# Self-attention's high and low output parts placed sooner, and the last loop's result and second products reordered, in a three-stage transformer kernel

## The chip, the cores and the metric

The kernel runs on one core of a Trainium2 chip. The metric is the device time of one execution in microseconds, the median of several runs.

## What is computed

The reference is a transformer block on `x` (64 batches of 256 tokens, width 256) followed by an attention layer whose keys come from a context of 77 tokens per batch.

```python
h1 = _ln(x, ln1_g, ln1_b)
x = _attn(h1, h1, a1_wq, a1_wk, a1_wv, a1_wo, a1_bo, d_q1, d_k1, d_v1, d_w1) + x
h2 = _ln(x, ln2_g, ln2_b)
x = _attn(h2, context, a2_wq, a2_wk, a2_wv, a2_wo, a2_bo, d_q2, d_k2, d_v2, d_w2) + x
h3 = _ln(x, ln3_g, ln3_b)
hg = h3 @ ff_w1 + ff_b1
a, g = jnp.split(hg, 2, axis=-1)
x = a * jax.nn.gelu(g, approximate=False) @ ff_w2 + ff_b2 + x
...
attended = _attention(norm_F_L, norm_X, norm_X, scale)
h = jax.nn.gelu(attended @ fc1_w.T + fc1_b, approximate=False)
cross_attended = h @ fc2_w.T + fc2_b
norm_cross = _layernorm(cross_attended, norm3_w, norm3_b)
self_attended = _attention(norm_cross, norm_cross, norm_cross, scale)
skip_connect = cross_attended + gamma1 * self_attended
return norm_F_L + gamma2 * skip_connect
```

`_attn` has 16 heads of width 16; it rounds q, k, v and the softmax weights to 8 bits before they are multiplied. `norm_F_L` is the normed result of the block, `norm_X` the normed context.

## The kernel before

It has three stages, each a loop written out in full, with semaphores set by hand. Every engine has its own list of work per step (`emit`), and the order in `emit` is the order on that engine; a step `t` works on several batches at once, so that each engine has work of different ages.

**Self-attention** (`self_attention`, prefix `a_` in the trace) takes one batch a step, 64 steps with some at both ends. For batch `t` TensorE makes scores in eight units of two heads (`scores`, L330) into one pair of PSUM banks, so unit u + 1 waits until ScalarE's exponential of unit u (`exp`, L527, written to `a_e`) has read them. GpSimd folds the exponentials, TensorE sums them (L346), VectorE takes reciprocals (L710), GpSimd splits these into three 16-bit parts (`split_reciprocals`, `a_r_split`, L788). A step later TensorE spreads them over the tokens (`spread`, L357) unit by unit, and VectorE multiplies and rounds (`quantise`, L715, eight a step). `weigh_base` (L366) opens the accumulation of the output in `a_o_ps`, `weigh` (L377) adds to it. One step after that ScalarE takes the output's high 16-bit part (`high_o`, L537) and VectorE the low one (`low_o`, L725); TensorE projects both (`project_o`). `weigh_base` of the next batch writes the same bank, so it waits for `low_o`:

```python
def weigh_base(t, j):
    hold(pe, s["o_lo_out"], t)
```

ScalarE also rounds q and k to 8 bits and widens them again (`round_q` L543, `round_k` L555, `widen_q` L549, `widen_k` L562). `quantise` of unit u waits for `spread` of unit u, and `spread` of unit u for `quantise` of unit u - 2.

**Cross-attention** follows; the change leaves it alone.

**The last loop** (`streamed_layers`, prefix `ff_`) takes two batches a step, 32 steps and five more that drain. Each step has eight slots `f`. In each slot TensorE runs `first(t, f)`, twelve matmuls of 512 columns (`ff_g_ps`, `ff_a_ps`); ScalarE makes the gate, VectorE the product and its low part (`product` L2027, `low` L2034). In the odd slots stand the second products of the step before, `second(t - 1, i)`, 24 matmuls each (`ff_out_ps`); VectorE adds the residual after every two (`residual`, L2046), and the second of these waits for products 2 and 3. The layers behind run beside this: at slot 1 `result(t - 4)` (L1847) makes the last product in the banks `ff_turn_ps`, and `result_of` (L2175) adds it on VectorE to `ff_z_wide`, which goes out by DMA; at slot 2 the normed context `cz` is turned (`turn_context`, L1755), then z3 (`turn_z3`, L1745) into the same banks:

```python
def turn_z3(p):
    pe.wait_ge(s["z3_wide_out"], p + 1)
    hold(pe, s["zt_lo_out"], KT * min(p + 3, S))
    hold(pe, s["result_out"], PB * max(p - 1, 0))
```

`variance4` (L2117 to L2127, four operations) needs the hidden layer; GpSimd raises it to the power -1/2 (`ff_rstd`, L2296), `factors4` (L2133 to L2142) uses that at slot 2, GpSimd splits the factors, and they are turned, multiplied to scores, and exponentiated. In the draining steps there is no `first`; the first of them (t = 32) still has the second products.

## Time and profile before

| | us |
|---|---|
| median of three runs | 3089.22 |
| lowest, highest | 3088.31, 3089.75 |
| the profiled execution | 3090.32 |
| its span | 3088.5 |
| TensorE busy | 2923.1 (95%) |
| VectorE busy | 2491.2 (81%) |
| ScalarE busy | 2040.1 (66%) |
| GpSimd busy | 1618.2 (52%) |

The span runs from the first to the last instruction; the execution has some 1.8 us more. TensorE's matmuls are pipelined and their ends are modelled, so its busy share is no measure of how near its peak it runs. The page's slices show the granted clock at 0.9 or more of full speed nearly throughout, less between the stages and at the end. Self-attention ends near 1080 us, cross-attention near 1800.

### The profile page before, as it was taken

What the parts mean: (1) busy time and instruction counts of PE and PEld (TensorE: products, weight loads), DVE (VectorE), ACT (ScalarE), POOL (GpSimd) and SP (SyncE); (2) the same over time, 40 slices, a digit from 0 to 9 for tenths busy, and PEclk for the clock granted to TensorE, in tenths of its full rate; (3) what the DMA queues carried; (4) which work ended last, traced back from release to release, by engine and by line L of the source; (5) the groups of instructions that cost most, each with busy time, mean ns of one, the idle gap of its engine ahead of it and who ended that gap; (6) DMA issues with size and microseconds to landing.
All of it is one profiled execution on the core that took longest, in us unless ns stands there. A gap on an engine that the chain in (4) does not pass through costs nothing. (4 is left out here: it accounts for less than half of the span.)

```text
span 3088.5 us, 86891 instructions
## 1 busy us (share of the span) xinstructions
PE 2923.1 (95%) x32844; PEld 2059.4 (67%) x32844; DVE 2491.2 (81%) x5061; ACT 2040.1 (66%) x3749; POOL 1618.2 (52%) x1966
## 2 busy tenths in 40 slices
PE   7999999999999689999999799999999999999995
PEld 4666666666666478878888556666666666666663
DVE  5999999999999678888888667777777777777764
ACT  6888888888888366777776445555555555555553
POOL 6777777777777456676666423333333333333222
PEclk9999999999999799999999899999999999999996
DMA  2111111011110131212121200000000000000000
GB/s 87 36 36 37 36 36 36 31 35 36 36 36 30 37 91 57 65 57 65 61 62 57 76 18 26 33 32 33 32 33 33 33 33 27 31 32 24 19 17 28
DMA packets 92230, 125.09 MB, mean 41 GB/s; under 512 B 32173, under 2 KB 42152, under 8 KB 91432
## 3 DMA queue, kind: packets, MB, share of 16 engines
q1 hardware_dynamic: 91816, 119.54, 11.9%
q8 instruction: 264, 4.33, 0.6%
q14 instruction: 150, 1.23, 0.1%
HBM read 69.12 MB, written 50.33 MB: 39 GB/s over the span
## 5 line engine op out<-in xcount | busy, mean ns | idle before, releaser
L527 ACT ACTIVATE a_e<-a_scores_ps,pre_mul_score 128x1024 f32<-128x1024 f32 x512 | 575.4, 1124 | 141.9 <-PE a_scores_ps L330 141.7
L715 DVE TENSOR_TENSOR a_p<-a_e,a_spread_ps 128x1024 uint8<-128x1024 f32 x512 | 597.9, 1211 | 84.4 <-PE a_spread_ps L357 84.4
L793 POOL TENSOR_TENSOR a_folded<-a_e 128x512 f32<-128x512 f32 x384 | 480.5, 1274 | 78.1 <-DVE a_z L703 53.6
L1969 ACT ACTIVATE ff_gate<-ff_g_ps,last_bias_g 128x512 f32<-128x512 f32 x256 | 175.7, 686 | 316.3 <-PE ff_g_ps L141 312.1
L2027 DVE SCALAR_TENSOR_TENSOR ff_u<-ff_a_ps,last_bias_a,ff_gate 128x512 f32<-128x512 f32 x256 | 190.5, 744 | 200.8 <-PE ff_a_ps L141 119.0
L1261 ACT ACTIVATE a_e<-a_scores_ps,pre_mul_score 128x512 f32<-128x512 f32 x320 | 214.8, 691 | 150.8 <-PE a_scores_ps L1133 145.7
L141 PE MATMUL ff_out_ps<-last_w_hi,ff_u_lo 128*128 128x256 f16 x1024 | 280.3, 274 | 0.0
L141 PE MATMUL ff_out_ps<-last_w_lo,ff_u_hi 128*128 128x256 f16 x1024 | 280.3, 274 | 0.0
L141 PE MATMUL ff_out_ps<-last_w_hi,ff_u_hi 128*128 128x256 f16 x1024 | 280.3, 274 | 0.0
L2309 POOL TENSOR_TENSOR ff_rstd<-ff_var_eps,last_half_power 128x4 f32<-128x4 f32 x32 | 32.3, 1008 | 450.5 <-DVE ff_part_total L2156 351.6
L1396 DVE TENSOR_TENSOR a_p<-a_e,a_spread_ps 128x512 uint8<-128x512 f32 x320 | 214.0, 687 | 30.7 <-PE a_spread_ps L1182 30.4
L330 PE MATMUL a_scores_ps<-a_q,a_k 32*128 32x256 f16 x2048 | 201.6, 274 | 20.2 <-ACT a_e L527 10.8
L2034 DVE SCALAR_TENSOR_TENSOR ff_u_lo<-ff_u,ff_u_hi 128x512 f16<-128x512 f32 x256 | 212.2, 829 | 0.0
L1890 ACT ACTIVATE ff_u_hi<-ff_u 128x512 f16<-128x512 f32 x256 | 159.3, 622 | 73.9 <-DVE ff_u L2027 73.9
L141 PE MATMUL ff_g_ps<-ff_zt_hi,last_w_hi 128*128 128x512 f16 x512 | 195.1, 381 | 1.5 <-DVE ff_zt_lo L2041 1.5
L141 PE MATMUL ff_g_ps<-ff_zt_hi,last_w_lo 128*128 128x512 f16 x512 | 194.6, 380 | 0.0
L141 PE MATMUL ff_a_ps<-ff_zt_hi,last_w_hi 128*128 128x512 f16 x512 | 194.5, 380 | 0.0
L141 PE MATMUL ff_g_ps<-ff_zt_lo,last_w_hi 128*128 128x512 f16 x512 | 194.5, 380 | 0.0
L141 PE MATMUL ff_a_ps<-ff_zt_lo,last_w_hi 128*128 128x512 f16 x512 | 194.3, 380 | 0.0
L141 PE MATMUL ff_a_ps<-ff_zt_hi,last_w_lo 128*128 128x512 f16 x512 | 194.3, 379 | 0.0
L1541 POOL TENSOR_TENSOR a_k_blocks<-a_k,pre_head_mask 128x616 f16<-128x616 f16 x128 | 152.6, 1213 | 69.1 <-ACT a_k L1309 69.1
L357 PE MATMUL a_spread_ps<-a_r_split,a_spread_sel 128*128 128x128 bf16 x2048 | 181.4, 222 | 3.0 <-DVE a_p L715 2.0
(323 smaller groups left out, 8600.3 us busy)
## 6 DMA issues: line engine op xcount, KB each, us to landing
a_xs<-x_dram SPq DMA_DIRECT2D x64, 256.0 KB, 2.8
x<-a_y SPq DMA_DIRECT2D x64, 256.0 KB, 2.6
a_x_ring<-x SPq DMA_DIRECT2D x64, 256.0 KB, 2.7
x<-a_x_ring SPq DMA_DIRECT2D x64, 256.0 KB, 2.8
last_x<-x SPq DMA_DIRECT2D x32, 512.0 KB, 3.6
out_dram<-ff_z_wide SPq DMA_DIRECT2D x32, 512.0 KB, 2.8
a_ctx<-ctx_turned_dram SPq DMA_DIRECT2D x64, 77.0 KB, 2.6
ff_ctx<-ctx_dram SPq DMA_DIRECT2D x32, 154.0 KB
```

What stands on the lines that cost most here:

```text
L141: ins = nc.tensor.matmul(out, s, m, start=start and i == 0, stop=stop and i == len(terms) - 1)
L330: ins = nc.tensor.matmul(scores_ps[:, hh, tt, :], k16[rows, j % 2, par, m, tt * P:(tt + 1) * P], q16[rows, j % 2, m, :], start=True, stop= ...
L357: ins = nc.tensor.matmul(spread_ps[u % 2][:, hh, half * QH:(half + 1) * QH], spread_sel[:, HU * u + hh, half, :], r_split[:, j % 2, :], st ...
L527: nc.scalar.activation(e[:, j % 2, u], scores_ps, ACT.Exp, scale=score_mul[:, 0:1]).then_inc(s["exp_out"], 1)
L715: nc.vector.tensor_tensor(p_bytes[u], e[:, j % 2, u], spread_ps[u % 2][:].unsqueeze(2).to_broadcast([P, HU, TT, N]), ALU.mult).then_inc(s[ ...
L793: nc.gpsimd.tensor_tensor(folded[:, u], e[:, j % 2, u, :, 0], e[:, j % 2, u, :, 1], ALU.add).then_inc(s["fold_out"], 1)
L1261: nc.scalar.activation(e[:, j % 2, u], scores_ps[u % SBANKS][:], ACT.Exp, scale=score_mul[:, 0:1]).then_inc(s["exp_out"], 1)
L1396: nc.vector.tensor_tensor(p_bytes[u], e[:, j % 2, u], spread_ps[(Q * j + u) % 2][:], ALU.mult).then_inc(s["p16_out"], 1)
L1890: nc.scalar.activation(u_hi[:, t % 2, f], u[:, f % 2], ACT.Copy, scale=SC / (SZ * SW)).then_inc(s["u_hi_out"], 1)
L1969: nc.scalar.activation(gate[:, f % 2], g_ps[f % 2][:], ACT.Gelu, bias=bias_g[:, f:f + 1], scale=1.0 / (SZ * SW)).then_inc(s["gate_out"], 1)
L2027: nc.vector.scalar_tensor_tensor(out=u[:, f % 2], in0=a_ps[f % 2][:], scalar=bias_a[:, f:f + 1], in1=gate[:, f % 2], op0=ALU.add, op1=ALU. ...
L2034: nc.vector.scalar_tensor_tensor(out=u_lo[:, t % 2, f], in0=u[:, f % 2], scalar=SC / (SZ * SW), in1=u_hi[:, t % 2, f], op0=ALU.mult, op1=A ...
```

## The change

It moves work within the lists of four places and changes no instruction. On ScalarE, self-attention's `high_o` goes ahead of the rounding of k and the fifth exponential. On VectorE, `low_o` goes ahead of the third quantise. In the last loop, TensorE's second products stand two by two in slots 1 and 5 in steps without `first`, and VectorE's `result_of` goes ahead of `variance4`. Self-attention's two moves hold in all steps; the two by two holds in one step alone.

```diff
@@ -580,12 +580,12 @@
                         round_q(t + 1, j + 1)
                     if cur:
                         exp(t, j, 3)
-                    if prep:
-                        round_k(t + 1, j + 1)
-                    if cur:
-                        exp(t, j, 4)
                     if done:
                         high_o(t - 2, j - 2)
+                    if prep:
+                        round_k(t + 1, j + 1)
+                    if cur:
+                        exp(t, j, 4)
                     if prep:
                         widen_q(t + 1, j + 1)
                     if cur:
@@ -755,10 +755,10 @@
                     if quant:
                         quantise(t - 1, j - 1, 0)
                         quantise(t - 1, j - 1, 1)
-                        quantise(t - 1, j - 1, 2)
                     if done:
                         low_o(t - 2, j - 2)
                     if quant:
+                        quantise(t - 1, j - 1, 2)
                         quantise(t - 1, j - 1, 3)
                     if turned:
                         low_z(t + 2, j + 2)
@@ -1869,8 +1869,11 @@
                                 turn_probs4(t - 3)
                             if near:
                                 turn_probs(t - 2)
-                        if f % 2 == 1 and done:
+                        if cur and f % 2 == 1 and done:
                             second(t - 1, f // 2)
+                        if not cur and f in (1, 5) and done:
+                            second(t - 1, f // 2)
+                            second(t - 1, f // 2 + 1)
                         if f == 1 and far:
                             result(t - 4)
                         if f == 3 and mid:
@@ -2199,10 +2202,10 @@
                             if near:
                                 normalise3(t - 2)
                         if f == 1:
+                            if far:
+                                result_of(t - 4)
                             if mid:
                                 variance4(t - 3)
-                            if far:
-                                result_of(t - 4)
                         if f == 2 and mid:
                             factors4(t - 3)
                         if f == 2 and near:
```

ScalarE in a step of self-attention, before, from the rounding of q to the sixth exponential (`a_e` is an exponential, `a_k` k rounded, `a_o_hi` the high part, the second `a_q` q widened):

```order
L543 ACTIVATE a_q<-a_proj_ps,pre_share_q,pre_mul_q 128x256 x2
L527 ACTIVATE a_e<-a_scores_ps,pre_mul_score 128x1024
L555 ACTIVATE a_k<-a_proj_ps,pre_share_k,pre_mul_k 128x256 x2
L527 ACTIVATE a_e<-a_scores_ps,pre_mul_score 128x1024
L537 ACTIVATE a_o_hi<-a_o_ps 128x512
L549 ACTIVATE a_q<-a_q 128x512
L527 ACTIVATE a_e<-a_scores_ps,pre_mul_score 128x1024
```

The same stretch with the change:

```order
L543 ACTIVATE a_q<-a_proj_ps,pre_share_q,pre_mul_q 128x256 x2
L527 ACTIVATE a_e<-a_scores_ps,pre_mul_score 128x1024
L537 ACTIVATE a_o_hi<-a_o_ps 128x512
L555 ACTIVATE a_k<-a_proj_ps,pre_share_k,pre_mul_k 128x256 x2
L527 ACTIVATE a_e<-a_scores_ps,pre_mul_score 128x1024
L549 ACTIVATE a_q<-a_q 128x512
L527 ACTIVATE a_e<-a_scores_ps,pre_mul_score 128x1024
```

The high part has moved past k's two roundings and one exponential.

VectorE in a step of self-attention, before, from the reciprocals (the five `a_p` are two quantise operations of the older batch and the first three of the newer one, `a_zt_lo` is z's low part, `a_v` v rounded):

```order
L710 RECIPROCAL a_recip<-a_sums_ps 128x128
L715 TENSOR_TENSOR a_p<-a_e,a_spread_ps 128x1024 x5
L725 SCALAR_TENSOR_TENSOR a_o_lo<-a_o_ps,a_o_hi 128x512
L715 TENSOR_TENSOR a_p<-a_e,a_spread_ps 128x1024
L720 TENSOR_TENSOR a_zt_lo<-a_proj_ps,a_zt_hi 128x512
L731 SCALAR_TENSOR_TENSOR a_v<-a_proj_ps,pre_mul_v,pre_share_v 128x512
```

With the change:

```order
L710 RECIPROCAL a_recip<-a_sums_ps 128x128
L715 TENSOR_TENSOR a_p<-a_e,a_spread_ps 128x1024 x4
L725 SCALAR_TENSOR_TENSOR a_o_lo<-a_o_ps,a_o_hi 128x512
L715 TENSOR_TENSOR a_p<-a_e,a_spread_ps 128x1024 x2
L720 TENSOR_TENSOR a_zt_lo<-a_proj_ps,a_zt_hi 128x512
L731 SCALAR_TENSOR_TENSOR a_v<-a_proj_ps,pre_mul_v,pre_share_v 128x512
```

The low part has moved past one quantise.

VectorE at slot 1 of the last loop, before, from the low part of slot 0 to `factors4` (`ff_outer`, `ff_forms` and the two `ff_var` are the variance, `ff_z_wide` is `result_of`):

```order
L2034 SCALAR_TENSOR_TENSOR ff_u_lo<-ff_u,ff_u_hi 128x512
L2117 TENSOR_TENSOR ff_outer<-ff_h 128x100
L2121 TENSOR_TENSOR ff_forms<-ff_outer,last_quad 128x100
L2125 TENSOR_REDUCE ff_var<-ff_forms 128x4
L2127 TENSOR_SCALAR ff_var<-ff_var 128x4
L2175 SCALAR_TENSOR_TENSOR ff_z_wide<-ff_turn_ps,ff_inv_total,ff_z_wide 128x256 x4
L2027 SCALAR_TENSOR_TENSOR ff_u<-ff_a_ps,last_bias_a,ff_gate 128x512
```

With the change (lines there stand three further down):

```order
L2037 SCALAR_TENSOR_TENSOR ff_u_lo<-ff_u,ff_u_hi 128x512
L2178 SCALAR_TENSOR_TENSOR ff_z_wide<-ff_turn_ps,ff_inv_total,ff_z_wide 128x256 x4
L2120 TENSOR_TENSOR ff_outer<-ff_h 128x100
L2124 TENSOR_TENSOR ff_forms<-ff_outer,last_quad 128x100
L2128 TENSOR_REDUCE ff_var<-ff_forms 128x4
L2130 TENSOR_SCALAR ff_var<-ff_var 128x4
L2030 SCALAR_TENSOR_TENSOR ff_u<-ff_a_ps,last_bias_a,ff_gate 128x512
```

`result_of` and the variance have changed places.

## Rows read from the trace of the kernel before

**Rows 1.** Waits of TensorE, last loop: who waited for whom, us in total, times, longest.

```profile
PE ff_turn_ps L1745 <- DVE ff_z_wide L2175: 14.7, 28, 0.6
```

**Rows 2.** Timeline, TensorE, last loop: start us, us, instruction [idle before <- who ended it].

```profile
1836.88 0.43 PE L1755 MATMUL ff_small_ps<-last_ident,ff_cz 77*128 77x77 f32 x4
1837.15 1.04 PE L1745 MATMUL ff_turn_ps<-last_ident,ff_z_wide 128*128 128x128 f32 x8
...
2422.38 0.60 PE L1847 MATMUL ff_turn_ps<-last_back_b,ff_au_all 128*128 128x256 f16 x4
2425.41 0.43 PE L1755 MATMUL ff_small_ps<-last_ident,ff_cz 77*128 77x77 f32 x4
2426.37 1.06 PE L1745 MATMUL ff_turn_ps<-last_ident,ff_z_wide 128*128 128x128 f32 x8 [0.53 <-DVE ff_z_wide L2175]
```

**Rows 3.** Timeline, VectorE, the same step of the last loop.

```profile
2422.17 1.49 DVE L2034 SCALAR_TENSOR_TENSOR ff_u_lo<-ff_u,ff_u_hi 128x512 f16<-128x512 f32 x1
2423.58 0.25 DVE L2117 TENSOR_TENSOR ff_outer<-ff_h 128x100 f32<-128x100 f32 x1
...
2424.57 1.66 DVE L2175 SCALAR_TENSOR_TENSOR ff_z_wide<-ff_turn_ps,ff_inv_total,ff_z_wide 128x256 f32<-128x256 f32 x4
...
2427.40 0.18 DVE L2133 TENSOR_TENSOR ff_u<-ff_h,ff_rstd 128x20 f32<-128x20 f32 x1
```

**Rows 4.** Windows, second products 1 and 2 of t = 32: engines' busy us, PEclk, DMA.

```profile
core 0: us, PE busy (x) PEld busy (x) DVE busy (x) ACT busy (x) POOL busy (x), PEclk, DMA share, GB/s
3018.48:3023.69 5.21, 5.21 (x26) 3.45 (x26) 0.73 (x2) 0.17 (x1) 0.04 (x1) 0.50 0.01 3
3026.19:3028.81 2.62, 2.62 (x29) 2.35 (x26) 1.33 (x5) 1.84 (x9) 0.00 (x0) 1.00 0.01 3
```

**Rows 5.** Timeline, TensorE, the same step, the turn of the context.

```profile
3012.15 0.48 PE L1755 MATMUL ff_small_ps<-last_ident,ff_cz 77*128 77x77 f32 x4 [2.25 <-DVE ff_cz L2082]
```

**Rows 6.** Timeline, VectorE, the step after it, t = 33.

```profile
3040.56 1.22 DVE L2121 TENSOR_TENSOR ff_forms<-ff_outer,last_quad 128x100 f32<-128x100 f32 x1
```

**Rows 7.** Timeline, GpSimd, t = 34: the power behind the variance.

```profile
3062.57 1.01 POOL L2296 TENSOR_TENSOR ff_rstd<-ff_var,last_half_power 128x4 f32<-128x4 f32 x1 [8.62 <-DVE ff_var L2127]
```

**Rows 8.** Timeline, ScalarE, a step of self-attention.

```profile
511.97 1.03 ACT L555 ACTIVATE a_k<-a_proj_ps,pre_share_k,pre_mul_k 128x256 int8<-128x256 f32 x2
...
512.87 1.14 ACT L527 ACTIVATE a_e<-a_scores_ps,pre_mul_score 128x1024 f32<-128x1024 f32 x1
...
513.87 0.63 ACT L537 ACTIVATE a_o_hi<-a_o_ps 128x512 f16<-128x512 f32 x1
...
514.35 0.67 ACT L549 ACTIVATE a_q<-a_q 128x512 f16<-128x512 int8 x1
```

**Rows 9.** Timeline, VectorE, the same step.

```profile
511.38 3.49 DVE L715 TENSOR_TENSOR a_p<-a_e,a_spread_ps 128x1024 uint8<-128x1024 f32 x3 [1.15 <-PE a_spread_ps L357]
...
514.78 0.69 DVE L725 SCALAR_TENSOR_TENSOR a_o_lo<-a_o_ps,a_o_hi 128x512 f16<-128x512 f32 x1
...
515.38 1.22 DVE L715 TENSOR_TENSOR a_p<-a_e,a_spread_ps 128x1024 uint8<-128x1024 f32 x1
```

**Rows 10.** Timeline, TensorE, matmuls (PE) and weight loads (PEld), the same step.

```profile
510.95 0.62 PE L357 MATMUL a_spread_ps<-a_r_split,a_spread_sel 128*128 128x128 bf16 x8
...
514.07 0.39 PE L330 MATMUL a_scores_ps<-a_q,a_k 32*128 32x256 f16 x4
...
514.88 0.39 PE L357 MATMUL a_spread_ps<-a_r_split,a_spread_sel 128*128 128x128 bf16 x4
...
515.52 0.33 PEld L366 LDWEIGHTS a_o_ps<-pre_minus_base,a_v_flat 128*128 128x128 f16 x4 [0.42 <-DVE a_o_lo L725]
515.52 0.61 PE L366 MATMUL a_o_ps<-pre_minus_base,a_v_flat 128*128 128x256 f16 x4 [0.25 <-DVE a_o_lo L725]
```

**Rows 11.** Timeline, GpSimd, the same step: the split's last operation.

```profile
510.46 0.42 POOL L788 TENSOR_TENSOR a_r_split<-a_rest_a,a_piece_b 128x128 bf16<-128x128 f32 x1
```

**Rows 12.** Timeline, TensorE, the last `weigh_base` of self-attention.

```profile
1053.79 1.03 PE L366 MATMUL a_o_ps<-pre_minus_base,a_v_flat 128*128 128x256 f16 x4 [1.12 <-DVE a_o_lo L725]
```

More of the change, by code:

```diff
@@ L582, in emit @@
                         exp(t, j, 3)
+                    if done:
+                        high_o(t - 2, j - 2)
                     if prep:
@@ L586, in emit @@
                         exp(t, j, 4)
-                    if done:
-                        high_o(t - 2, j - 2)
                     if prep:
```

## The prediction

> **What bounds the kernel.** I read the page first, then the waits, then one steady step of each layer by the timeline, engine by engine. The page shows TensorE busy for 95% of 3088.5 us. So only a wait that ends last on TensorE is worth anything, and three such places are touched.
>
> In the last loop the list of waits names a single cause on TensorE between 1900 and 2990 us: in 28 steps the turn of z3 waits for VectorE's `ff_z_wide`, that is for `result_of` [rows 1]. In the step shown, TensorE starts the turn of the context at 2425.41 and the turn of z3 at 2426.37, 0.96 later. In the early step that has no `result_of` yet, the same two are 0.27 apart (1836.88 and 1837.15) [rows 2]. So a step loses 0.69 us there. VectorE shows why: `low` starts at 2422.17, then the variance runs from 2423.58 to 2424.57, and only then the four operations of `result_of`, 1.66 us [rows 3]. Their input was there: TensorE's `result` started at 2422.38 and took 0.60, done by 2422.98 [rows 2].
>
> In self-attention the step is about 15.7 us. TensorE waits in it for `low_o` before `weigh_base`: 0.42 us by the weight load, 0.25 by the matmul [rows 10]. VectorE does three quantise operations in a row from 511.38, `low_o` at 514.78 and the fourth quantise at 515.38 [rows 9]. ScalarE rounds k (from 511.97), does the fifth exponential (512.87) and then `high_o` (513.87), with no gap [rows 8]. But the first quantise had waited 1.15 us for a spread [rows 9]. GpSimd's `r_split` ends at 510.46 + 0.42 = 510.88 and that spread starts at 510.95 [rows 11, 10]. So there is a second ring, VectorE, GpSimd's split, spread, quantise, whose length the change leaves alone.
>
> The end of the program is a chain of small steps at a low clock, where TensorE idles between them.
>
> **The change, part by part.**
>
> 1. *`result_of` ahead of the variance, steady steps.* It can start when `low` ends, at 2423.58, and ends at 2423.58 + 1.66 = 2425.24. TensorE would come to the turn of z3 at 2425.41 + 0.27 = 2425.68 [rows 2, 3]. The wait goes, with 0.4 to spare. Late next is the variance: it ends at 2425.24 + 0.99 = 2426.2, GpSimd's power takes 1.01 (the row of it is from the end, same shape) [rows 7], so 2427.3, and the `factors4` that needs it stands at 2427.40 [rows 3]. It just fits. Nothing is added on any engine, so 28 x 0.69 = **-19.3 us**. Bounds: the idle column gives 14.7 in all [rows 1]; the other end is 20, if the start of the next matmuls closes up too. I take 19.3, since starts are measured on both sides. The Trainium skill (Perfetto Trace Analysis, Tensor Engine Instruction) says that the profiler works out a matmul's end from its size and does not observe it. By that rule the distance of starts is the measure, and rows 2 agree (0.69 a step against 0.53 in the idle column); by the idle column the sum would be 4.6 us smaller.
>
> 2. *Second products two by two.* This happens in one step, the first without `first`. Before, product 1 follows the turns at the lower of the two clock levels: 5.21 us at a granted clock of 0.50, against 2.62 at 1.00 for the same 24 matmuls [rows 4]. Now it stands ahead of `result`, before the 2.25 us in which TensorE waits for `cz` [rows 5], and runs warm, mostly inside that wait. `result` itself comes 2.6 later, and `result_of` now waits for it with the variance queued behind; that is paid from the same wait. Product 3 moves ahead of the turned probabilities, so the last residual and its statistics start sooner. Against it: with product 1 gone from the middle, product 2 finds the clock low, and up to 2.6 comes back. Least gain 5.21 - 2.62 = 2.6, most 5.21 + 2.62 = 7.8. I take 5.21 + 1.6 (the turns that product 3 overtakes, twelve matmuls: eight of that shape take 1.06 [rows 2]) - 2.6 = **-4.2**.
>
> 3. *`result_of` first in the steps after it.* In the next step the turn of z3 waits for `result_of` behind a variance in which one product takes 1.22 us, while GpSimd's multiplication runs [rows 6]; in all 2 us of variance leave the path, but the other branch (variance, power, factors) is then later and meets it at the scores: I take **-1.4**, between 0 and -2.0. The Trainium skill (GPSIMD Engine Reference, Specifications) says that GpSimd shares SBUF interfaces with VectorE and contends with VectorE instructions of two SBUF inputs. Row 3040.56 has two such inputs and agrees; `result_of` has one, the other is PSUM, so by that rule it would not be stretched in the variance's place, and if it were, this term would be about 1 us smaller. In the step after that there is no turn of z3, and the variance is itself the path: the power of 1.01 that ran under `result_of` [rows 7] now stands behind both, **+1.0**.
>
> 4. *`high_o` and `low_o` sooner, steady steps.* `high_o` holds ScalarE from 513.87 to 514.35, 0.48 [rows 8]. Put ahead of k's rounding it makes the fifth exponential 0.48 later. That one is awaited: it ends at 512.87 + 1.14 = 514.01, and TensorE's next scores start at 514.07, because they need its bank [rows 8, 10]. So scores, the turn of z and the fourth spread are all 0.48 later. In return `low_o` is ready long before, and the wait at `weigh_base` goes: 0.25 at least, 0.42 at most. I take 0.41, by the weight load, which heads the group. Net 0.07 slower in each of some 60 steps: **+4.2**. Bounds per step: 0.48 - 0.25 = +0.23, and below 0.06 only if ScalarE's delay meets slack that I don't see: 0 as an end, or a gain of the whole 0.42 x 60 (a rival below). The fourth quantise needs the fourth spread: 0.43 from a spread's start to its quantise (510.95 to 511.38), so 514.88 + 0.48 + 0.43 = 515.79 instead of 515.38 [rows 9, 10], 0.4 late on VectorE, and z's low part, v's rounding and two more quantise operations queue behind it. I cost that at nothing: the second ring has become shorter than the first, and the delay sits in the wait of 1.15 as a later start of the whole VectorE step. If that cover is gone it costs 0.4 a step.
>
> 5. *The same, last three steps of self-attention.* Here ScalarE has room, so only the gain is left: the wait of 1.12 before the last `weigh_base` [rows 12], about as much one step earlier, and 0.4 before that: **-2.4**, between 0 and -3.
>
> No DMA moves, and SP's order is the same; the stores at the end follow their results.
>
> Sum: -19.3 - 4.2 - 1.4 + 1.0 + 4.2 - 2.4 = **-22.1**. The profiled execution took 3090.3 (a span of 3088.5 and 1.8 around it), 1.1 more than the median of the runs, so 3068.2 becomes **3067.1** beside 3089.2.
>
> **The rivals.**
>
> A. *Self-attention gains.* The wait at `weigh_base` is the bound and the later exponential finds slack: another -4.2 - 0.25 x 60 = -19, so 3048. For it: the wait stands in nearly every step. Against: scores follow the exponential by 0.06, and the ring through `r_split` is tight to 0.07 [rows 10, 11]. 8%.
>
> B. *The last loop gives part back.* The variance, now later, makes `factors4` and what follows late, or a further wait shows up once the first is gone; then the last loop gains 0.3 to 0.5 a step, 3073 to 3078. For it: `factors4` has 0.1 to spare. Against: 0.4 of slack at the turn itself. 12%.
>
> C. *Slower: the two rings close in series in self-attention.* The exponential's 0.48 is not paid back and the 0.4 at the fourth quantise adds to it: a later quantise makes the split later, the split the spread, the spread the scores and their exponential. It decides once TensorE between that spread and the fifth scores, or the spreads at the step's end that wait for quantise, have no slack left; I find under 0.1 there. Price 0.86 x 60 = 51.6: 3089.2 - 23.9 - 2.4 + 51.6 = 3114. Against: each ring by itself comes out at 15.8 or less. 4%.
>
> D. *Half of that.* Only the 0.4 is added, 0.47 x 60 = 28: 3091, no change. 4%.
>
> E. *The two by two does nothing, or the products go cold as a pair*: 3071. It lies within the range.
>
> **How the numbers follow.** My forecast, E with it, 72%, its own range 3060 to 3075 (the last loop between -14.7 and -20, the end between 0 and -10, self-attention between -3 and +8, not all at one end). With B the range is 3058 to 3077, which holds 8 in 10. 0.2% of the time is 6.2 us, about what a measurement can tell: faster by more is the forecast, A and B, 92%; within it D, 4%; slower C, 4%.
>
> **What would show it.** In the new profile the waits should no longer name the turn of z3 behind `ff_z_wide` in the steady steps, its start should follow the turn of the context by 0.27, and steps there should be 0.7 shorter. In self-attention the wait of `weigh_base` for `a_o_lo` should be gone, a wait of about 0.4 for `a_e` should stand before the fifth scores and one of the fourth quantise for its spread, the step longer by under 0.1. Near the end the four second products should stand in pairs, and the last residual some 4 us sooner. A step of self-attention that is shorter, or longer by 0.2 and more, would prove point 4 wrong; a new wait of TensorE in the last loop would prove point 1 wrong.

## The result and the profile after

The changed kernel takes 3081.03 us in the median of 13 runs (3078.55 to 3088.51), the kernel before 3089.35 in 13 runs beside it (3087.52 to 3096.45). The ratio is 0.9970, with an interval of 0.9961 to 0.9978: faster by 8.3 us where 22 were forecast, 4 us above the stated range.

Where the time went is read from four dates of the two profiled executions: the start of self-attention's last residual (`a_y`), of the first and of the last gated product of the last loop (`ff_u`), and the end of VectorE's last operation, the last `result_of` (10.5 us of storing and closing follow it in both).

| us | before | after | difference | forecast |
|---|---|---|---|---|
| to the last residual of self-attention | 1066.92 | 1078.26 | +11.3 | +1.8 |
| cross-attention, to the first product | 708.70 | 709.39 | +0.7 | 0 |
| last loop, to its last product | 1226.36 | 1210.88 | -15.5 | -19.3 |
| the end | 75.94 | 70.89 | -5.1 | -4.6 |
| sum | 3077.92 | 3069.42 | -8.5 | -22.1 |

In self-attention, the first residual is 1.5 later (79.83 and 81.31), the next 60 steps take 959.63 instead of 945.77 (+13.9), and the last three steps 4.0 less. The 1.5 is no part of the change: a kernel with the old self-attention (e9 below) has its first residual at 81.40. Nor is the 4.0 firm: in five executions with the old order of `high_o` and `low_o` (before, e1, e5, e8, e9) the last three steps took 37.8 to 41.8 us, in four with the new one (the change, e4, e6, e7) 36.2 to 37.9. The median step is 16.01 us, it was 15.76. So the +4.2 of point 4 is the term that failed.

Waits of TensorE in the changed kernel from 300 to 900 us (who waited for whom, us in total, times, longest):

```profile
PE a_scores_ps L330 <- ACT a_e L527: 10.9, 36, 0.5
PE a_proj_ps L141 <- issue: 8.1, 38, 0.2
PE a_spread_ps L357 <- POOL a_r_split L788: 0.8, 3, 0.4
```

The wait of `weigh_base` [rows 10] is gone. Two stand in its place: the one before the scores behind the fifth exponential was forecast (0.30 instead of about 0.4; these are the sixth scores, the forecast calls them the fifth), the one before the output projection was not. One step, TensorE (start, us, instruction, idle before it and who ended it):

```profile
516.79 0.39 PE L330 MATMUL a_scores_ps<-a_q,a_k 32*128 32x256 f16 x4
...
522.80 0.39 PE L330 MATMUL a_scores_ps<-a_q,a_k 32*128 32x256 f16 x4 [0.30 <-ACT a_e L527]
523.12 0.66 PE L388 MATMUL a_proj_ps<-pre_ident,a_z 128*128 128x128 f32 x4
523.61 0.39 PE L357 MATMUL a_spread_ps<-a_r_split,a_spread_sel 128*128 128x128 bf16 x4
523.83 0.60 PE L366 MATMUL a_o_ps<-pre_minus_base,a_v_flat 128*128 128x256 f16 x4
...
526.07 0.27 PE L141 MATMUL a_proj_ps<-pre_wo_hi,a_o_hi 128*128 128x256 f16 x1 [0.21 <-issue]
...
532.80 0.39 PE L330 MATMUL a_scores_ps<-a_q,a_k 32*128 32x256 f16 x4
```

The same step on ScalarE, and then on VectorE:

```profile
517.30 1.11 ACT L527 ACTIVATE a_e<-a_scores_ps,pre_mul_score 128x1024 f32<-128x1024 f32 x1 [0.32 <-PE a_scores_ps L330]
518.32 1.01 ACT L543 ACTIVATE a_q<-a_proj_ps,pre_share_q,pre_mul_q 128x256 int8<-128x256 f32 x2
519.21 1.12 ACT L527 ACTIVATE a_e<-a_scores_ps,pre_mul_score 128x1024 f32<-128x1024 f32 x1
520.21 0.61 ACT L537 ACTIVATE a_o_hi<-a_o_ps 128x512 f16<-128x512 f32 x1
520.69 1.05 ACT L555 ACTIVATE a_k<-a_proj_ps,pre_share_k,pre_mul_k 128x256 int8<-128x256 f32 x2
521.59 1.15 ACT L527 ACTIVATE a_e<-a_scores_ps,pre_mul_score 128x1024 f32<-128x1024 f32 x1
```

```profile
519.77 2.35 DVE L715 TENSOR_TENSOR a_p<-a_e,a_spread_ps 128x1024 uint8<-128x1024 f32 x2 [1.16 <-PE a_spread_ps L357]
...
524.03 1.22 DVE L715 TENSOR_TENSOR a_p<-a_e,a_spread_ps 128x1024 uint8<-128x1024 f32 x1 [0.18 <-PE a_spread_ps L357]
525.17 0.68 DVE L720 TENSOR_TENSOR a_zt_lo<-a_proj_ps,a_zt_hi 128x512 f16<-128x512 f32 x1
```

Read as one chain these rows close on themselves. The third scores start at 516.79 and their exponential at 517.30. From there ScalarE has no gap, with 0.48 of `high_o` in its way, until the fifth exponential ends at 522.74. The scores behind it start at 522.80, then the turn of z, the fourth spread, the fourth quantise at 524.03, and z's low part, which ends at 525.85. The output projection at 526.07 has waited for that, and TensorE then runs without a wait to the third scores of the next step at 532.80. That is 16.01 after 516.79, the length of the step. The profile calls the projection's wait "issue"; `project_o` says what it is: it writes the PSUM bank that holds the turned z, and z's low part must have read that first, so it waits for `zt_lo_out` (L423). VectorE's wait before the first quantise is 1.16, as it was [rows 9]. It did not shrink.

In the last loop, the list of TensorE's waits between 1900 and 2990 us no longer holds the 28 waits of [rows 1]. Its one entry is another:

```profile
PE ff_turn_ps L1712 <- DVE ff_nft_lo L2092: 0.2, 1, 0.2
```

A step, TensorE and then VectorE, as in [rows 2, 3]:

```profile
2430.28 0.43 PE L1755 MATMUL ff_small_ps<-last_ident,ff_cz 77*128 77x77 f32 x4
2430.55 1.04 PE L1745 MATMUL ff_turn_ps<-last_ident,ff_z_wide 128*128 128x128 f32 x8
2434.01 0.65 PE L1763 MATMUL ff_small_ps<-last_fc,ff_nxt 128*77 128x4 f32 x8
2434.69 1.06 PE L1712 MATMUL ff_turn_ps<-last_ident,ff_z 128*128 128x128 f32 x8
```

```profile
2428.45 1.64 DVE L2178 SCALAR_TENSOR_TENSOR ff_z_wide<-ff_turn_ps,ff_inv_total,ff_z_wide 128x256 f32<-128x256 f32 x4
2430.02 0.24 DVE L2120 TENSOR_TENSOR ff_outer<-ff_h 128x100 f32<-128x100 f32 x1
...
2432.26 0.17 DVE L2136 TENSOR_TENSOR ff_u<-ff_h,ff_rstd 128x20 f32<-128x20 f32 x1
...
2433.14 1.40 DVE L2092 SCALAR_TENSOR_TENSOR ff_nft_lo<-ff_turn_ps,last_nb,ff_nft_hi 128x512 f16<-128x512 f32 x2
```

The turn of z3 follows the turn of the context by 0.27, as forecast. But the turn of the next batch's z (L1712) writes the banks that `ff_nft_lo` reads, and that is the last of VectorE's row and ends at 2434.54. The turn starts 0.68 behind the first of the matmuls before it, in the median of 27 steps; in the kernel before it was 0.51 in all of them. The list has this wait only once, since the idle column hardly shows it; the distance of the starts does. So the step is 38.97 instead of 39.53: 0.56 gained, not 0.69.

Near the end, the two pairs of second products at t = 32, as windows (engines' busy us, granted clock, DMA):

```profile
3003.22:3008.47 5.25, 5.25 (x54) 4.71 (x49) 4.41 (x18) 0.49 (x2) 2.65 (x3) 1.00 0.00 0
3017.97:3023.99 6.02, 6.02 (x52) 5.12 (x50) 2.50 (x10) 3.16 (x16) 0.67 (x3) 0.87 0.01 1
```

Product 1 runs at the upper level now [rows 4]; the second pair spends part of its time at the lower one (0.87 on average) and takes 0.8 longer, where up to 2.6 was allowed.

### The profile page after: what moved, and what is told of

It reads as the page before. It is cut to its first block and busy times, and to the rows that moved or that the text cites. A ratio compares the mean times of both kernels' runs of the same rounds, so it can differ in the third digit from the quotient of the medians.

```text
span 3079.9 us, 86891 instructions
## 1 busy us (share of the span) xinstructions
PE 2918.3 (95%) x32844; PEld 2059.0 (67%) x32844; DVE 2491.3 (81%) x5061; ACT 2045.8 (66%) x3749; POOL 1620.2 (53%) x1966
```

## The experiments

Twelve kernels, each a few lines away from the changed kernel. Columns: median us; ratio, with its interval, to the kernel before run beside it (whose median was 3089.4 to 3092.5, so that ratios compare better than medians); median step of self-attention; of the last loop; the end as above. Stretches are taken from the trace of one execution.

| run | median | ratio (interval) | step, self | step, last | end |
|---|---|---|---|---|---|
| the change | 3081.03 | 0.9970 (0.9961 to 0.9978) | 16.01 | 38.97 | 70.9 |
| e1_no_sa | 3069.26 | 0.9927 (0.9913 to 0.9940) | 15.76 | 38.98 | 70.8 |
| e2_high_only | 3090.22 | 0.9995 (0.9986 to 1.0003) | 16.01 | 38.98 | 70.8 |
| e3_exp_first | 3085.56 | 0.9980 (0.9971 to 0.9988) | 16.06 | 38.98 | 70.9 |
| e4_moments_gap | 3090.80 | 0.9996 (0.9988 to 1.0005) | 16.01 | 38.98 | 70.7 |
| e5_extra_end | 3077.08 | 0.9952 (0.9939 to 0.9965) | 15.78 | 38.98 | 70.4 |
| e6_project_later | 3069.77 | 0.9936 (0.9922 to 0.9949) | 15.79 | 38.98 | 70.6 |
| e7_project_stats | 3074.55 | 0.9954 (0.9940 to 0.9968) | 15.79 | 38.98 | 70.7 |
| e8_low_z3_first | 3072.25 | 0.9935 (0.9921 to 0.9949) | 15.75 | 38.81 | 73.3 |
| e9_two_only | 3086.02 | 0.9985 (0.9977 to 0.9994) | 15.75 | 39.53 | 72.0 |
| e10_loops | 3082.98 | 0.9972 (0.9961 to 0.9983) | 16.01 | 38.98 | 71.0 |
| e11_loops_stats | 3065.57 | 0.9918 (0.9905 to 0.9931) | 15.65 | 38.81 | 71.3 |
| e12_stats_late_start | 3057.07 | 0.9884 (0.9867 to 0.9900) | 15.65 | 38.81 | 71.3 |

The steps repeat to 0.01; the medians do not repeat so well, so the mechanism is read from the steps. Cross-attention, the same code in all of them, took 706.5 (e5) to 716.0 us (e8) in the profiled executions.

**e1_no_sa: without self-attention's two moves.** Both orders of self-attention are as before.

> The change without its two moves in self-attention; both moves of the last loop stay. Theory (the lost time is self-attention's, 0.25 us in each of some 60 steps): the step of self-attention is 15.75 us again, as before, and the time 3081 - 12 = 3069, 3066 to 3072. Rival (the last loop brought less than its rows say, and self-attention's part is a difference between executions): 3075 to 3081. In the last loop both expect the step of 38.98 us that the changed kernel shows.

Step 15.76, time 3069.3, as the theory has it. The missing 12 us are self-attention's, and the last loop's part alone makes a kernel 0.7% faster than before.

**e2_high_only: `low_o` back at its old place.**

```diff
                         quantise(t - 1, j - 1, 1)
+                        quantise(t - 1, j - 1, 2)
                     if done:
                         low_o(t - 2, j - 2)
                     if quant:
-                        quantise(t - 1, j - 1, 2)
                         quantise(t - 1, j - 1, 3)
```

> The change with low_o back at its old place behind the third quantise; high_o stays early. Theory (high_o makes the fifth exponential late, with it the scores, the turn of z and the spread that the fourth quantise waits for): the loss stays, the step is 15.95 to 16.05 us and the time 3079 to 3083, with TensorE waiting about 0.3 before the fifth scores. Rival (the earlier low_o takes VectorE's time where the quantise operations need it): the step is 15.75 to 15.80, the time 3067 to 3071.

The step stays at 16.01, with 0.30 of waiting before the scores in the trace: the loss comes with `high_o`, not with `low_o`. The time is 7 us above the range. About 3 of that are self-attention's: its last residual comes at 1081.2 instead of 1078.3, though the steps are equal. The last three steps take 40.0 instead of 37.3, which lies in the spread of the old order (37.8 to 41.8), so it is not shown that the late `low_o` costs this. 3 more are cross-attention's in this execution.

**e3_exp_first: the fifth exponential ahead of k's rounding.**

```diff
                     if done:
                         high_o(t - 2, j - 2)
-                    if prep:
-                        round_k(t + 1, j + 1)
                     if cur:
                         exp(t, j, 4)
                     if prep:
+                        round_k(t + 1, j + 1)
+                    if prep:
                         widen_q(t + 1, j + 1)
```

> The change with k's rounding put behind the fifth exponential, so that high_o is early and the exponential is not late (it is about 0.4 sooner than before the change); k's rounding ends 0.15 later than in the changed kernel. Theory: the wait before the fifth scores goes; the turn of z now waits about 0.1 for k's rounding, the fourth quantise is at most 0.1 late, the step is 15.70 to 15.85 us and the time 3066 to 3074. Rival (it is low_o's place, or any move on ScalarE, that costs): the step stays at 16.0 and the time at 3081.

Not as expected: 16.06, above even the rival's 16.0. TensorE's waits in one step:

```profile
524.47 0.63 PE L388 MATMUL a_proj_ps<-pre_ident,a_z 128*128 128x128 f32 x4 [0.37 <-issue]
527.42 0.27 PE L141 MATMUL a_proj_ps<-pre_wo_hi,a_o_hi 128*128 128x256 f16 x1 [0.24 <-issue]
```

The wait before the scores is gone, and the turn of z waits 0.37 instead: it uses the bank of k's projection, which the rounding frees (`k8_out`). I had put that at 0.1. What follows is as late as in the change: fourth spread, fourth quantise, z's low part, projection.

**e4_moments_gap: all of VectorE's moments into its wait.**

```diff
                         quantise(t - 2, j - 2, 7)
+                    if real(t + 3):
+                        moments_of(t + 3, j + 3)
                     if quant:
...
-                    if real(t + 3):
-                        moments_of(t + 3, j + 3)
```

> The change with VectorE's moments of a later batch (some 0.95 us a step) taken from the end of its step and put into its wait of 1.15 before the first quantise. Theory (VectorE from the first quantise to the end of its step, then reciprocal, GpSimd's split, spread and the next first quantise are one closed ring, whose length is the step): the ring is some 0.7 shorter, what is left is ScalarE's late fifth exponential, 0.39 above TensorE's own 15.41, so the step is 15.75 to 15.85 us and the time 3067 to 3072. Rival 1 (TensorE's new waits of 0.30 and 0.21 are the price by themselves, VectorE's order does not matter): 15.95 to 16.05, 3080 to 3082. Rival 2 (the first forecast's reading, that the wait of 1.15 is slack): no change either, since slack was not what bound it.

The theory fell. The step is 16.01 to the hundredth, as the first rival had it:

```profile
PE a_scores_ps L330 <- ACT a_e L527: 17.4, 39, 0.5
PE a_proj_ps L141 <- issue: 8.1, 37, 0.4
```

VectorE now waits twice, 0.24 before the residual and 0.43 before the reciprocal, so its loop with GpSimd is open, and the step does not care. What binds passes through both of TensorE's waits: the loop of three engines described above. One caution: the moved piece is longer than the wait that it fills, since one small operation took 1.00 us (below), and the fourth quantise waits only 0.01 for its spread. By itself the run is thus no proof; e6 is. The time is 9 above the rival's range: self-attention ends 6.6 later than in the change, as its first residual comes at 86.46 instead of 81.31 (e12 below).

**e5_extra_end: is the wait of 1.15 slack?** On the kernel of e1:

```diff
                         moments_of(t + 3, j + 3)
+                    if real(t + 3):
+                        nc.vector.bn_stats(spare_moments[:, t % 4], xs[:, (t + 3) % XRING, 0])
```

> The change without its two moves in self-attention, and one more statistics operation of VectorE (0.33 us, into a tile that nobody reads) at the end of each step of self-attention, behind the moments; nobody waits for it. This measures whether VectorE's wait of 1.15 before the first quantise is slack. Forecast's reading (a delay sits in that wait): step 15.76 us as before, time 3069. Rival (the wait is part of a closed loop, reciprocal, GpSimd's split, spread, first quantise, then VectorE without a gap to the next reciprocal): 15.76 + 0.33 = 16.09, time 3069 + 20 = 3089.

Neither: the step is 15.78. The wait before the first quantise is still 1.15, so the 0.33 does not sit there. It sits where I had not looked, behind `a_var_eps`: VectorE otherwise idles 0.15 there before z, waiting for GpSimd's power, and that wait is gone; by starts, z follows the residual by 0.90 before and by 0.65 here. The place had a cover of its own, and the run leaves the question to e10. (The profiled execution of e5 is its shortest, 3069.08; the median is 8 longer, and no trace shows where, so the time is not read.)

**e6_project_later: the loop cut at the projection.**

```diff
                         spread(t - 1, j - 1, 4)
-                    if done:
-                        project_o(t - 2, j - 2, 0)
                     if quant:
                         spread(t - 1, j - 1, 5)
+                    if done:
+                        project_o(t - 2, j - 2, 0)
```

> The whole change, and on TensorE the first half of the output projection goes behind the spread that follows it, so that it no longer waits for z's low part. Theory (a loop of three engines binds the changed kernel: fourth quantise, z's low part, the projection, TensorE to the next step's second scores, ScalarE from their exponential through high_o to the fifth one, the scores behind it, turn of z, spread, fourth quantise; 16.01 with no slack): the loop is some 0.3 shorter, the next one is VectorE's and GpSimd's at 15.76, so the step is 15.74 to 15.83 us and the time 3065 to 3071. Rival 1 (the wait before the scores is the price by itself, whatever the projection does): 15.95 to 16.02, 3079 to 3081. Rival 2 (VectorE's and GpSimd's loop, 0.25 longer by the late quantise, is what binds): also 16.0.

15.79 and 3069.8: one spread moved ahead of six matmuls gives back 0.22 of the 0.25. (The scores that this expectation calls the second are the third.) Both rivals are out: `high_o` is as early as in the change, the exponential as late, and VectorE's order the same. That the sixth spread itself is sooner can't be what helped: in the change VectorE does the fifth and sixth quantise without a wait (2.34 for both, from 526.43). The fourth quantise is now 4.05 behind the first, where it was 4.26 in the change and 4.00 before. TensorE's waits now:

```profile
PE a_spread_ps L357 <- POOL a_r_split L788: 9.8, 37, 0.5
PE a_scores_ps L330 <- ACT a_e L527: 0.9, 3, 0.4
```

**e7_project_stats: the same, and VectorE's loop shortened.**

```diff
                         quantise(t - 2, j - 2, 7)
+                    if real(t + 3):
+                        moments_of(t + 3, j + 3)
...
                     if real(t + 3):
-                        moments_of(t + 3, j + 3)
+                        aggregate(t + 3, j + 3)
```

Here `moments_of` keeps the two statistics operations; `aggregate` is the rest of it.

> The same as the run before, and VectorE's two statistics operations of a later batch (0.67 us) go from the end of its step into its wait before the first quantise; the other three small operations stay at the end. Theory (behind the loop of three engines it is VectorE's and GpSimd's loop that sets the step of 15.76, and it is now 0.67 shorter): 15.40 to 15.68 us, time 3046 to 3063. Rival (TensorE itself needs 15.7 a step): 15.72 to 15.80, 3065 to 3069.

A step of 15.79 again, the rival's side; the time is above both ranges, as the first residual comes at 86.03 instead of e6's 80.50 (e12 below). The list of waits has one entry, `a_scores_ps` for `a_e`, 17.5 us in 39 steps. Between these waits TensorE and ScalarE have no other: third scores, their exponential, ScalarE without a gap through `high_o` to the fifth exponential, the scores behind it, TensorE without a gap to the third scores. This loop of two engines is 15.79, and without `high_o` in it, as in the kernel before, it would be 0.48 shorter. It is what point 4 had worked out as 0.07 slower; it is 0.03. The rival's reason was another: TensorE itself needs 15.65 (e11 below), and this loop 0.14 more.

**e8_low_z3_first: `ff_nft_lo` ahead of `factors4`,** on the kernel of e1.

```diff
-                        if f == 2 and mid:
-                            factors4(t - 3)
                         if f == 2 and near:
                             low_z3(t - 2)
+                        if f == 2 and mid:
+                            factors4(t - 3)
```

> The change without its two moves in self-attention, and in the last loop VectorE's low part of the normed result (ff_nft_lo) goes ahead of factors4 in slot 2. Theory (of the 0.69 a step that the turn of z3 gave back, 0.14 went to the turn of the next batch's z, which needs that low part and got 0.69 earlier than VectorE did): the step falls from 38.98 to 38.83 us, the time by 4 from 3069 to 3065. Rival (factors4, now 1.4 later, makes the turn of the stacks or the scores wait): 38.95 or more, 3068 or more.

The step is 38.81. TensorE, from the turn of the context:

```profile
2420.88 0.43 PE L1755 MATMUL ff_small_ps<-last_ident,ff_cz 77*128 77x77 f32 x4
2421.15 1.04 PE L1745 MATMUL ff_turn_ps<-last_ident,ff_z_wide 128*128 128x128 f32 x8
2424.61 0.65 PE L1763 MATMUL ff_small_ps<-last_fc,ff_nxt 128*77 128x4 f32 x8
2425.12 1.07 PE L1712 MATMUL ff_turn_ps<-last_ident,ff_z 128*128 128x128 f32 x8
```

The turn of z starts 0.51 after the matmuls before it instead of 0.68. With this second wait gone too, the step is 0.72 shorter than before (39.53 - 38.81), the whole of the 0.69. The time does not show it: the last loop is 4.7 us shorter than e1's, the end 2.5 longer (e11, which keeps the old order in the draining steps, ends in 71.3), and cross-attention in this execution 6.7 longer.

**e9_two_only: second products two by two alone.** The kernel before with that one hunk.

> The kernel before with the second products two by two as its only change. Theory (the end of the program, from the last product of the gate to the last store, took 75.9 us before and 70.9 with the change, and the pairs bring most of it): the end is 71 to 73 us, the steady step of the last loop stays at 39.53, the time 3085 to 3087. Rival (the pairs do nothing and result_of ahead of the variance brings it all): the end stays at 75 to 76, the time at 3089 to 3091.

The end is 71.98, so the pairs bring 4.0; `result_of` ahead of the variance the other 1.1. (In the nine runs that have the last loop of the change, the end is 70.4 to 71.0.)

**e10_loops: out of both new loops.** To e6's edit come:

```diff
                     if done:
                         high_o(t - 2, j - 2)
-                    if prep:
-                        round_k(t + 1, j + 1)
                     if cur:
                         exp(t, j, 4)
                     if prep:
-                        widen_q(t + 1, j + 1)
+                        round_k(t + 1, j + 1)
                     if cur:
                         exp(t, j, 5)
                     if turned:
                         high_z(t + 2, j + 2)
+                    if prep:
+                        widen_q(t + 1, j + 1)
...
-                    if turned:
-                        turn_z(t + 2, j + 2)
                     if quant:
                         spread(t - 1, j - 1, 3)
                         weigh_base(t - 1, j - 1)
                         weigh(t - 1, j - 1, 0)
+                    if turned:
+                        turn_z(t + 2, j + 2)
```

> The whole change with three more moves in self-attention. ScalarE: high_o, fifth exponential, k's rounding, sixth exponential, z's high part, q's widening. TensorE: the turn of z goes behind weigh_base and the first weigh, the first half of the output projection behind the spread that follows it. Theory (with the exponential early, the turn of z no longer waiting for k's rounding and the projection no longer waiting for z's low part, only the loop of VectorE and GpSimd is left): step 15.70 to 15.80 us, time 3064 to 3070, and TensorE waits for GpSimd's split before the first spread, 0.2 to 0.4 a step. Rival (ScalarE and TensorE alone make a loop of this length, as the run with the statistics moved suggests): step 15.75 to 15.85 with the wait before the scores behind the fifth exponential.

Missed, and the most telling run. TensorE waits as the theory said, for the split before the first spread alone, yet the step is 16.01; neither the theory nor the rival has that. VectorE, and then TensorE (its only wait of that step, and the turn of z) and ScalarE:

```profile
519.69 2.35 DVE L715 TENSOR_TENSOR a_p<-a_e,a_spread_ps 128x1024 uint8<-128x1024 f32 x2 [1.15 <-PE a_spread_ps L357]
...
525.09 0.69 DVE L720 TENSOR_TENSOR a_zt_lo<-a_proj_ps,a_zt_hi 128x512 f16<-128x512 f32 x1 [0.18 <-ACT a_zt_hi L532]
```

```profile
519.25 0.62 PE L357 MATMUL a_spread_ps<-a_r_split,a_spread_sel 128*128 128x128 bf16 x8 [0.26 <-POOL a_r_split L788]
523.76 0.66 PE L388 MATMUL a_proj_ps<-pre_ident,a_z 128*128 128x128 f32 x4
524.46 0.60 ACT L532 ACTIVATE a_zt_hi<-a_proj_ps 128x512 f16<-128x512 f32 x1 [0.45 <-PE a_proj_ps L388]
```

The low part in the kernel before, in the step of [rows 9]:

```profile
516.54 0.69 DVE L720 TENSOR_TENSOR a_zt_lo<-a_proj_ps,a_zt_hi 128x512 f16<-128x512 f32 x1
```

z is turned later, so its high part is later, VectorE idles 0.18 before the low part, which is 0.24 later against the first quantise than before (5.40 behind it instead of 5.16), and the step is 0.25 longer. The wait of 1.15 stands beside it and takes none of it. That answers what e5 left open: VectorE from the first quantise to the next reciprocal, GpSimd's split and the spread are a closed loop that is as long as the step, and 1.15 is a link of it. From the reciprocal to the next first quantise it is 4.30 or 4.31 in the kernel before, the change, e5, e6 and e10; the way from there to the next reciprocal is 11.45, 11.69, 11.47, 11.49 and 11.70, and the step differs by that alone.

**e11_loops_stats: that loop shortened too,** by e7's edit, and e8's in the steps that have `first`.

> As e10, and VectorE's two statistics operations in its wait before the first quantise; in the last loop ff_nft_lo ahead of factors4 in the steps that have first. Theory (now no loop is left that was seen, TensorE's own work is some 15.2 to 15.4 a step): step 15.35 to 15.60 us, the last loop's step 38.81, time 3045 to 3060. Rival (a loop through TensorE that no wait has shown yet holds 15.75): step 15.70 to 15.80, time 3061 to 3066.

15.65 and 38.81: the step of self-attention is between the two ranges, the time in the rival's. TensorE's list of waits from 300 to 900 us holds 0.6 us in all, and none between 1900 and 2950:

```profile
PE a_scores_ps L330 <- ACT a_e L527: 0.4, 1, 0.4
PE a_proj_ps L141 <- issue: 0.2, 1, 0.2
```

So 15.65 is TensorE's own time in this order of the program, as far as the list shows; my 15.2 to 15.4 was too low.

**e12_stats_late_start: the early statistics only once there are quantise operations.**

```diff
-                    if real(t + 3):
+                    if real(t + 3) and quant:
                         moments_of(t + 3, j + 3)
...
+                    if real(t + 3) and not quant:
+                        moments_of(t + 3, j + 3)
```

> As e11, but in the first steps of self-attention, which have no quantise operations yet, the two statistics operations stay at the end of the step. In every run that had them early (e4, e7, e11) the first residual came at 85.7 to 86.5 us, in the others at 79.8 to 82.2: VectorE stood in front of a batch that was not loaded yet. Theory: the first residual at 80 to 82 again, the steady steps 15.65 and 38.81 as in e11, the time 4 to 5 us less than e11's 3065.6: 3060 to 3063. Rival (the late start is made up later, since the steady steps have no wait): the time stays at 3064 to 3067.

The first residual comes at 80.56 instead of 85.69, the steps are unchanged, and the time is 3057.07: 1.2% faster than before, 0.9% faster than the change, below even the theory's range. (The profiled executions of e11 and e12 differ by the 5 us of the start; the rest of the 8.5 between the medians no trace shows.)

## Why the prediction was wrong

**Point 4 failed,** in these words: "z's low part, v's rounding and two more quantise operations queue behind it. I cost that at nothing", because "the delay sits in the wait of 1.15". The step is 0.25 longer where it put 0.07; 0.2 and more was its own sign of being wrong. Everything up to there held in kind: `high_o` takes 0.48 (520.21 to 520.69), the exponential is late by it, the scores wait 0.30, `weigh_base` no longer waits, the fourth quantise idles 0.18 for its spread and is 0.26 later against the first (forecast 0.4). Then two things were wrong. First, I named what queues behind the late quantise on VectorE and not who waits for it: z's low part is 0.25 late, the projection waits for its bank, TensorE is late, so are the next third scores, their exponentials, and again the fourth quantise. Cutting that link alone gives back 0.22 of the 0.25 (e6); the remaining 0.03, in the loop of two engines that e7 shows, is the net that I had put at 0.07. Second, the wait of 1.15 is no slack. It was 1.14 to 1.16 in the kernel before, in the change, and in e5, e6 and e10, and in e10 a delay of 0.24 on VectorE costs 0.25. So the delay of the fourth quantise is paid in full as long as it stands; it shrinks only where its cause goes (0.26 in the change, 0.05 in e6). The text had the price of the lost cover, "0.4 a step", and rival D (0.47 a step) is the nearest of the rivals on self-attention; C and D were given 4% each on the strength of that wait.

**Point 1** was right about the wait that it removed, missed the next one, and was 3.8 us too large. "Late next is the variance", `factors4` "just fits": it does. Late next was further on in the same row of VectorE, `ff_nft_lo`, which the turn of the next z waits for. VectorE's row there now stands 0.69 later against TensorE, more than the slack at that turn: 0.16 a step went there (38.97 - 38.81 in e8 and e11). This is rival B's mechanism below its price: the loop gained 0.56 a step, B had 0.3 to 0.5. A new wait of TensorE in the last loop was also what the forecast had named as the sign against this point. On the measure, starts were the right one: with both waits gone a step is 0.72 shorter, where the idle column showed 0.53. The Trainium skill says that a matmul's end in the profile is worked out from its size and not observed (Perfetto Trace Analysis, Tensor Engine Instruction); the trace agrees, as idle times made from such ends were 0.19 short here.

**Point 2,** 4.2 forecast, 4.0 measured (e9), which is in part luck. Product 1 did go into the wait for `cz`, which is gone. The pair behind it lost less to the lower clock than the 2.6 allowed (6.53 us in e9 at a granted 0.78, where the first pair takes 5.25 at 1.00), and counted from the last gated product the last residual comes 5.3 sooner. But the turned probabilities that product 3 overtook are awaited too, by an operation that VectorE does before `cz`. In e9:

```profile
3041.19 0.18 DVE L2113 TENSOR_TENSOR ff_hidden<-ff_small_ps,ff_inv_total 128x16 f32<-128x16 f32 x1 [1.61 <-PE ff_small_ps L1840]
```

Before, it had no such wait. So `cz` is only 3.9 sooner.

**Point 3,** -1.4 and +1.0 forecast, together -1.1 measured (e9 against the change). Of its parts, the variance at t = 33 is no longer stretched (its second operation 0.26 instead of 1.22 [rows 6]), nor is `result_of` in its place, 1.65 while GpSimd's multiplication runs: with the rule of the Trainium skill on VectorE's two SBUF inputs (GPSIMD Engine Reference, Specifications) the trace agrees. The wait of the stacks at t = 34 grew from 4.32 to 5.32, the forecast 1.0. **Point 5,** 2.4 forecast, 4.0 between the two profiled executions; by the scatter given above it can be anything from 0 to 5.

Summed, the error is 9.7 in the steady steps of self-attention, 3.8 in the last loop, and some 2 of the start and cross-attention, less 2.1 gained in the two drains.

## What to carry to other kernels

In a pipelined loop, a wait is slack only if nothing upstream of it depends on what comes behind it in the step before: follow the wait's releaser back through the engines, and if you arrive at the waiting engine one step earlier, the wait is a link of a loop. When that loop is as long as the step, such a wait absorbs nothing; only another wait within the loop can, as the one before z did in e5. When an operation gets later, list who waits for each operation queued behind it, on the other engines too, with buffers and banks as well as data (here a bank shared by the turned z and the output projection). Two moves that each look free are cheap to separate: the half of this change that touched the last loop was worth more alone (0.9927) than with the other half (0.9970).

## What the runs showed that I had not expected

TensorE's idle column was no measure of what a step could gain, in either direction. In self-attention it idled 0.25 to 0.42 a step at one wait, and the step without any wait is only 0.11 shorter (15.76 to 15.65); in the last loop it showed 0.53, and 0.72 were there.

A VectorE operation on 128 x 2 elements, 0.17 us in its old place, took 1.00 us in e4:

```profile
524.96 1.00 DVE L696 TENSOR_SCALAR a_var_eps<-a_mean_var 128x2 f32<-128x2 f32 x1
524.67 1.27 POOL L793 TENSOR_TENSOR a_folded<-a_e 128x512 f32<-128x512 f32 x1
```

It ends at 525.96. GpSimd's fold of the exponentials had started 0.29 before it and ends at 525.94. In the kernel before it takes 0.17 in all 38 steps between 300 and 900 us, and GpSimd does nothing at that time. The Trainium skill (SBUF — State Buffer, Who interferes with whom) says that a tensor_scalar operation of VectorE can need the port pair that it shares with GpSimd, and then waits until GpSimd's instruction is over; these rows agree. It is a reason to place small operations of VectorE by what GpSimd does at that time.

Moving a load's consumer earlier in every step cost 5 us once, before the pipeline was full (first residual at 85.69 in e11, 80.56 in e12): VectorE stood, in order, in front of a batch that was still being loaded. In e11:

```profile
28.03 0.75 DVE L688 BATCH_NORM_STATS2 a_moments<-a_xs 128x6 f32<-128x256 f32 x2 [7.94 <-DMA a_xs<-x_dram]
```
